# Decoder kernel: attention and feed-forward in one written order per engine

### Which function is being tuned?

```python
x = _layernorm(x + _L0_attn_ref(x, ...))          # 6 linear-attention layers, 128 tokens x 128
# _L0_xattn_ref(ctx, x): 16 heads of 8 columns, first causal on x, then on ctx
def _mha(q_in, kv_in, ...):
    scores = jnp.einsum('bhqd,bhkd->bhqk', q, k) / np.sqrt(DH)
    attn = jax.nn.softmax(scores, axis=-1)
    return jnp.einsum('bhqk,bhkd->bhqd', attn, v)...reshape(b, s, d) @ wo + bo
x1 = _layer_norm(_mha(x, x, causal) + x, sa_g, sa_bt)
y = _layer_norm(_mha(x1, ctx) + x1, ca_g, ca_bt)
h = jax.nn.relu(y @ f_w1 + f_b1) @ f_w2 + f_b2
x = _layernorm(x + _layer_norm(h + y, f_g, f_bt))
x = _layernorm(x + (jax.nn.relu(x @ w1 + b1) @ w2 + b2))   # expert 0, with gamma and beta
```

### What does the change do?

The block functions are gone: each of the five engines gets one written list of steps from the first scores to the end, with both batches mixed in it. The exponentials are issued in half strips (two heads), both batches' scores are made without waiting for the other's block, and each strip's copy out of PSUM is assigned by a table: DVE takes 11 copies and ACT 5 (before, 8 each). The feed-forward of batch 0 moves wholly behind the last weighted values of batch 1, and its matmuls stand between those of batch 1. The filler matmuls of this stretch are gone, as are the waits tied to whole blocks. The load of ACT's square-root table moves from before batch 1's first hidden layer to behind it. Cut to its core, and with the old block functions left out, since they stand above:

```diff
+PROBS_COPIED = (
+    (((True, 1), (False, 1), (True, 2), (True, 3)), ((True, 4), (False, 2), (True, 5), (True, 6))),
+    (((True, 1), (True, 2), (False, 1), (False, 2)), ((True, 3), (True, 4), (True, 5), (False, 3))),
+)
...
+    late(0)
...
+    score_max(0, SELF, 0)
+    next_features(1, SELF)
+    score_max(0, SELF, 1)
+    score_max(0, SELF, 2)
+    project_keys(1)
+    project_values(1)
+    score_max(0, SELF, 3)
+    probs_out(0, SELF, 0)
+    score_max(1, SELF, 0)
+    probs_out(0, SELF, 2)
+    probs_out(0, SELF, 3)
+    score_max(1, SELF, 1)
+    score_max(1, SELF, 2)
+    heads_reciprocal(0, SELF)
+    heads_out(0, SELF)
+    score_max(1, SELF, 3)
+    probs_out(1, SELF, 0)
+    statistics(0, N_SELF, tile(0, 1), s.O_done[0], 1)
+    aggregate(0, N_SELF)
+    probs_out(1, SELF, 1)
+    layer_norm(0, N_SELF, tile(0, 1), m.yn)
+    next_features(0, CROSS)
+    heads_reciprocal(1, SELF)
+    heads_out(1, SELF)
+    score_max(0, CROSS, 0)
+    score_max(0, CROSS, 1)
+    statistics(1, N_SELF, tile(1, 1), s.O_done[1], 1)
+    aggregate(1, N_SELF)
+    score_max(0, CROSS, 2)
+    layer_norm(1, N_SELF, tile(1, 1), m.yn)
+    probs_out(0, CROSS, 0)
+    next_features(1, CROSS)
+    score_max(0, CROSS, 3)
+    probs_out(0, CROSS, 2)
+    score_max(1, CROSS, 0)
+    score_max(1, CROSS, 1)
+    probs_out(0, CROSS, 3)
+    score_max(1, CROSS, 2)
+    score_max(1, CROSS, 3)
+    probs_out(1, CROSS, 0)
+    heads_reciprocal(0, CROSS)
+    heads_out(0, CROSS)
+    probs_out(1, CROSS, 1)
+    probs_out(1, CROSS, 2)
+    statistics(0, N_CROSS, tile(0, 1), s.O_done[0], 2)
+    aggregate(0, N_CROSS)
...
+    statistics(0, N_FFN, tile(0, 1), s.D_done[0], 1)
+    aggregate(0, N_FFN)
+    scale_forward(0, 0)
     join(0, 0)
-    block_norm(1, CROSS)
-    joined_moments(0, 0)
-    joined_norm(0, 0)
-    forward_moments(1, 0)
...
+    def softmax(b, t, r, half):
+
         act.wait_ge(s.max_done[b], STRIPS * t + r + 1)
-        for j in range(HS):
+        for j in (2 * half, 2 * half + 1):
             h = HS * r + j
             last = act.activation(m.prob[b][:, h, :], m.banks[b][:, r, P * j:P * j + P], ACT.Exp, bias=m.negmax[b][:, h:h + 1])
...
+    softmax(0, SELF, 0, 0)
+    softmax(0, SELF, 0, 1)
+    queries(1, SELF)
+    softmax(0, SELF, 1, 0)
+    softmax(0, SELF, 1, 1)
+    softmax(0, SELF, 2, 0)
+    softmax(0, SELF, 2, 1)
+    softmax(0, SELF, 3, 0)
+    softmax(0, SELF, 3, 1)
+    probs_out(0, SELF, 1)
+    softmax(1, SELF, 0, 0)
+    softmax(1, SELF, 0, 1)
+    weighted(0, SELF, 0)
+    weighted(0, SELF, 1)
+    softmax(1, SELF, 1, 0)
+    softmax(1, SELF, 1, 1)
+    softmax(1, SELF, 2, 0)
+    heads(0, SELF)
+    softmax(1, SELF, 2, 1)
+    softmax(1, SELF, 3, 0)
+    softmax(1, SELF, 3, 1)
+    probs_out(1, SELF, 2)
+    probs_out(1, SELF, 3)
+    weighted(1, SELF, 0)
+    weighted(1, SELF, 1)
+    queries(0, CROSS)
+    heads(1, SELF)
+    softmax(0, CROSS, 0, 0)
+    softmax(0, CROSS, 0, 1)
+    softmax(0, CROSS, 1, 0)
+    softmax(0, CROSS, 1, 1)
+    softmax(0, CROSS, 2, 0)
+    softmax(0, CROSS, 2, 1)
+    probs_out(0, CROSS, 1)
+    queries(1, CROSS)
+    softmax(0, CROSS, 3, 0)
+    softmax(0, CROSS, 3, 1)
+    weighted(0, CROSS, 0)
+    softmax(1, CROSS, 0, 0)
+    softmax(1, CROSS, 0, 1)
+    softmax(1, CROSS, 1, 0)
+    softmax(1, CROSS, 1, 1)
+    weighted(0, CROSS, 1)
+    softmax(1, CROSS, 2, 0)
+    softmax(1, CROSS, 2, 1)
+    softmax(1, CROSS, 3, 0)
+    softmax(1, CROSS, 3, 1)
+    heads(0, CROSS)
+    probs_out(1, CROSS, 3)
+    weighted(1, CROSS, 0)
+    weighted(1, CROSS, 1)
+    features(0, T_FFN, CROSS)
     heads(1, CROSS)
-    act.wait_ge(s.fill_set, 1)
-    act.activation(m.warm[:, :], m.fill[:, 0:1], ACT.Sqrt).then_inc(s.warm_done, 1)
+    relu(0, 0, 0)
+    relu(0, 0, 1)
+    relu(0, 0, 2)
...
+    def mask_base(b, r):
+
+        if r == 0:
+            pe.wait_ge(s.xT_ready[b], SELF + 1)
             pe.wait_ge(s.mask_set, 2)
             pe.wait_ge(s.ident_bf_set, 2)
-        for r in (0, 2, 3, 1):
-            if r == 1:
-                pe.wait_ge(s.qT_ready[b], t + 1)
-            if t == SELF:
-                pe.matmul(m.banks[b][:, r, :], m.ident_bf[:, :], m.mask[:, :, :], start=True, stop=False, skip_group_check=True)
...
+    def scores(b, t, half):
 
         pe.wait_ge(s.qT_ready[b], t + 1)
         if t == CROSS:
             pe.wait_ge(s.kT_cross_ready, HS * B)
-        for r in range(STRIPS):
+        else:
+            pe.wait_ge(s.kT_ready, b + 1)
+        for r in ((2 * half, 2 * half + 1) if (b, t) == (0, SELF) else range(STRIPS) if half == 0 else ()):
             rows = slice(STRIP * r, STRIP * r + STRIP)
...
-    def attention(b, t):
-
-        other, before = 1 - b, t if b else t - 1
-        if before < SELF:
-            keep_warm(1, 3, 4)
-            keep_warm(1, 3, 4)
-            keep_warm(1, 3, 4)
...
-        weighted(b, t, 3)
-
-    keep_warm(1, 3, 2)
...
+    attention_features(0, SELF)
+    outcome(1, DEPTH - 1)
+    attention_queries(0, SELF)
+    attention_keys(0)
+    attention_values(0)
+    mask_base(0, 0)
+    mask_base(0, 1)
+    scores(0, SELF, 0)
+    mask_base(0, 2)
+    attention_features(1, SELF)
+    mask_base(0, 3)
+    scores(0, SELF, 1)
+    attention_queries(1, SELF)
+    attention_keys(1)
+    mask_base(1, 0)
+    attention_values(1)
+    mask_base(1, 1)
+    probs(0, SELF, 0)
+    mask_base(1, 2)
+    mask_base(1, 3)
+    scores(1, SELF, 0)
+    probs(0, SELF, 1)
+    probs(0, SELF, 2)
+    probs(0, SELF, 3)
+    weighted(0, SELF, 0)
+    weighted(0, SELF, 1)
+    weighted(0, SELF, 2)
+    weighted(0, SELF, 3)
+    weighted_back(0, SELF, 0)
+    weighted_back(0, SELF, 1)
+    probs(1, SELF, 0)
+    heads_back(0, SELF)
+    attention_residual(0, SELF)
+    probs(1, SELF, 1)
+    attention_out(0, SELF)
+    weighted(1, SELF, 0)
+    probs(1, SELF, 2)
+    probs(1, SELF, 3)
+    weighted(1, SELF, 1)
+    attention_features(0, CROSS)
+    weighted(1, SELF, 2)
+    weighted(1, SELF, 3)
+    attention_queries(0, CROSS)
+    weighted_back(1, SELF, 0)
+    weighted_back(1, SELF, 1)
+    scores(0, CROSS, 0)
+    heads_back(1, SELF)
+    attention_residual(1, SELF)
+    attention_out(1, SELF)
+    probs(0, CROSS, 0)
+    attention_features(1, CROSS)
+    probs(0, CROSS, 1)
+    weighted(0, CROSS, 0)
+    attention_queries(1, CROSS)
+    probs(0, CROSS, 2)
+    weighted(0, CROSS, 1)
+    scores(1, CROSS, 0)
+    weighted(0, CROSS, 2)
+    probs(0, CROSS, 3)
+    weighted_back(0, CROSS, 0)
+    weighted(0, CROSS, 3)
+    probs(1, CROSS, 0)
+    weighted_back(0, CROSS, 1)
+    probs(1, CROSS, 1)
+    weighted(1, CROSS, 0)
+    heads_back(0, CROSS)
+    attention_residual(0, CROSS)
+    probs(1, CROSS, 2)
+    weighted(1, CROSS, 1)
+    probs(1, CROSS, 3)
+    attention_out(0, CROSS)
+    weighted(1, CROSS, 2)
+    weighted(1, CROSS, 3)
+    weighted_back(1, CROSS, 0)
+    weighted_back(1, CROSS, 1)
+    forward_features(0, 0)
     heads_back(1, CROSS)
-    keep_warm(1, 3, 2)
     attention_residual(1, CROSS)
+    forward_hidden(0, 0, 0)
     attention_out(1, CROSS)
-    keep_warm(1, 3, 8)
-    keep_warm(0, 3, 4)
+    forward_hidden(0, 0, 1)
+    forward_hidden(0, 0, 2)
+    forward_residual(0, 0)
+    forward_hidden(0, 0, 3)
+    forward_out(0, 0, 0)
+    forward_out(0, 0, 1)
+    forward_out(0, 0, 2)
+    forward_out(0, 0, 3)
     forward_features(1, 0)
-    keep_warm(0, 3, 3)
-    forward_hidden(1, 0)
-    keep_warm(0, 3, 0)
+    forward_hidden(1, 0, 0)
+    forward_hidden(1, 0, 1)
+    forward_hidden(1, 0, 2)
+    forward_hidden(1, 0, 3)
+    forward_residual(1, 0)
+    forward_out(1, 0, 0)
+    forward_out(1, 0, 1)
+    forward_out(1, 0, 2)
+    forward_out(1, 0, 3)
     forward_features(0, 1)
-    keep_warm(0, 3, 0)
-    forward_out(1, 0)
-    forward_hidden(0, 1)
-    keep_warm(1, 3, 0)
-    forward_out(0, 1)
-    keep_warm(1, 3, 0)
-    keep_warm(0, 3, 4)
-    keep_warm(1, 3, 0)
-    keep_warm(0, 3, 0)
+    forward_hidden(0, 1, 0)
+    forward_hidden(0, 1, 1)
+    forward_hidden(0, 1, 2)
+    forward_residual(0, 1)
...
```

More of the change, by code:

```diff
@@ L333, in gpsimd_program, with residual_base, first_late @@
     pool.tensor_tensor(m.shift[:, 1, :], m.row[:, 4 + R_BT, :], m.row[:, R_B2, :], ALU.add).then_inc(s.shift_set, 1)
-    for b in range(B):
+    def residual_base(b):
         pool.wait_ge(s.x1_ready[b], 1)
         pool.tensor_tensor(m.base[b][:, :], m.x1[b][:, :], m.row[:, R_BO, :], ALU.add).then_inc(s.base_ready[b], 1)
+    def first_late(b):
+        pool.wait_ge(s.x1_ready[b], 1)
         pool.tensor_tensor(m.late[b][:, :], m.x1[b][:, :], m.row[:, R_FBT, :], ALU.add).then_inc(s.late_ready[b], 1)
@@ L360, in rebase_joined @@
         pool.tensor_tensor(m.base[b][:, :], m.x2[b][:, :], m.row[:, 3 + R_B2, :], ALU.add).then_inc(s.base_ready[b], 1)
[L362 to L365, removed]
+    residual_base(0)
+    first_late(0)
+    first_late(1)
+    residual_base(1)
+    power2(0, N_SELF)
+    rebase(0, SELF)
+    power2(1, N_SELF)
+    rebase(1, SELF)
```

(258 more changed lines are left out.)

42 lines of the change are left out of this document (17 added, 25 removed).

### What did one profiled run look like?

One profiled execution on the slowest core, in us unless ns is written; L12 is line 12 of the kernel. 1 busy time (PEld: TensorE's weight loads), 2 busy tenths in 40 slices (PEclk: granted clock), 3 DMA queues, 4 the chain that ended last, 5 costly groups with the idle time before them and its releaser, 6 DMA issues.

```text
span 100.2 us, 1941 instructions; the slowest of 8 cores (99.8 to 100.2 us)
## 1 busy us (share of the span) xinstructions
PE 83.8 (84%) x637; PEld 60.8 (61%) x637; DVE 61.7 (62%) x210; ACT 61.0 (61%) x220; POOL 33.7 (34%) x90
## 2 busy tenths in 40 slices
PE   5978899999998989999999787967967989797800
PEld 3658667766786757873695255444535778595800
DVE  1266787767876778746763497289179426437481
ACT  2707646477574774650994499599769947362510
POOL 6656351472404654319200013005003203642500
PEclk9999999999999999999999999999999999999999
DMA  1539899950000000000000000000000000000001
GB/s 34 127 61 231 210 279 279 303 221 7 0 0 0 0 0 7 0 0 0 0 0 7 0 0 0 3 3 0 7 0 0 0 0 0 0 7 0 0 0 52
DMA packets 1894, 4.60 MB, mean 46 GB/s; under 512 B 214, under 2 KB 860, under 8 KB 1884
## 3 DMA queue, kind: packets, MB, share of 16 engines
q1 hardware_dynamic: 1728, 4.21, 15.6%
q10 hardware_dynamic: 156, 0.27, 0.7%
HBM read 4.34 MB, written 0.13 MB: 45 GB/s over the span
## 4 chain that ended last, share of the span: by engine, by line
PE 59%; DVE 19%; ACT 7%; issue 5%; DMA 4%; POOL 3%; SPq 0%; DVEq 0%; POOLq 0%
PE psum L822 20%; PE psum L819 8%; DMA own<-in_own 4%; PE psum L1024 4%; PE psum L893 3%; ACT ek L639 3%; PE psum L1005 3%; PE psum L1011 3%; PE psum L1033 3%; POOL rstd L344 3%; PE psum L1068 3%; DVE qw L447 3%; DVE stats L511 2%; PE psum L827 2%; PE psum L980 2%
## 5 line engine op out<-in xcount | busy, mean ns | idle before, releaser
L743 ACT ACTIVATE prob<-psum,negmax 128x128 f32<-128x128 f32 x64 | 17.3, 399 | 2.7 <-DVE negmax L526 2.5
L344 POOL TENSOR_TENSOR rstd<-mv,minus_half 128x1 f32<-128x1 f32 x9 | 5.0, 554 | 32.1 <-DVE mv L513 32.1
L526 DVE TENSOR_REDUCE negmax<-psum 128x4 f32<-128x512 f32 x16 | 10.4, 678 | 8.1 <-PE psum L1005 7.1
L262 POOL TENSOR_TENSOR rstd<-var,minus_half 128x1 f32<-128x1 f32 x12 | 6.6, 552 | 21.5 <-DVE var L398 21.5
L639 ACT ACTIVATE ek<-psum,nkmax 128x128 f32<-128x128 f32 x12 | 4.4, 368 | 11.4 <-DVE nkmax L418 11.4
L827 PE MATMUL psum<-fill 128*128 128x256 bf16 x63 | 10.0, 311 | 1.2 <-DVE fill L381 1.2
L1011 PE MATMUL psum<-ident,prob 128*128 128x128 f32 x64 | 9.6, 275 | 0.5 <-ACT prob L743 0.5
L827 PEld LDWEIGHTS psum<-fill 128*128 128x128 bf16 x63 | 6.9, 112 | 3.6 <-DVE fill L381 1.2
L1011 PEld LDWEIGHTS psum<-ident,prob 128*128 128x128 f32 x64 | 7.3, 141 | 1.2 <-ACT prob L743 1.2
L822 PE MATMUL psum<-hT,w_layer 128*128 128x128 f32 x48 | 7.3, 275 | 0.0
L822 PE MATMUL psum<-vT,ekT 128*128 128x128 f32 x24 | 5.8, 325 | 0.6
(11 more groups left out here) (139 smaller groups left out, 198.2 us busy)
## 6 DMA issues: line engine op xcount, KB each, us to landing
w<-in_w SPq DMA_DIRECT2D x2, 512.0 KB, 13.7
row<-in_rows SPq DMA_DIRECT2D x1, 896.0 KB, 12.7
w_layer<-in_w_layer SPq DMA_DIRECT2D x1, 768.0 KB, 8.3
w_layer<-in_w_layer SPq DMA_DIRECT2D x2, 256.0 KB, 3.3
w_att<-in_w_att SPq DMA_DIRECT2D x1, 512.0 KB, 10.6
w_layer<-in_w_layer ACTq DMA_DIRECT2D x1, 256.0 KB, 3.1
context<-in_context SPq DMA_DIRECT2D x1, 128.0 KB, 4.6
out<-result SPq DMA_DIRECT2D x2, 64.0 KB, 1.6
```

The costliest lines, as they stand in the source:

```text
L262: pool.tensor_tensor(m.rstd[b][:, :], m.var[b][:, 1:2], m.minus_half[:, :], ALU.pow).then_inc(s.rstd_done[b], 1)
L344: pool.tensor_tensor(m.rstd2[b][:, :], m.mv[b][:, 1:2], m.minus_half[:, :], ALU.pow).then_inc(s.rstd2_done[b], 1)
L526: dve.tensor_reduce(m.negmax[b][:, HS * r:HS * r + HS], m.banks[b][:, r, :].rearrange("p (j n) -> p j n", j=HS), AX.X, ALU.max, negate=Tru ...
L743: last = act.activation(m.prob[b][:, h, :], m.banks[b][:, r, P * j:P * j + P], ACT.Exp, bias=m.negmax[b][:, h:h + 1])
```

### What were the times without the change?

| what | value |
|---|---|
| median of the runs | 101.98 us (101.76 to 103.21) |
| profiled execution, its own time | 101.95 us |
| its span on the slowest core | 100.2 us (cores 99.8 to 100.2) |
| mean granted TensorE clock of the cores | 0.986 to 1.000 |
| busy over the span | PE 84%, DVE 62%, ACT 61%, POOL 34% |
| ACT busy in 58 to 74 us (16 us, nearly two blocks) | 3.92 + 2.69 + 3.76 + 2.70 = 13.07 us |
| DVE busy in the same stretch | 3.72 + 1.29 + 3.79 + 1.33 = 10.13 us |
| PE busy in 90 to 94 and in 94 to 98 us | 3.09 and 1.37 us |
| matmuls of the filler that keeps TensorE busy (L827) | 63 in all, 25 of them behind 50 us |

### Did it help?

Faster: a run takes 5.4% less time than it did.

The changed kernel takes 96.63 us (median of 96.50, 96.52, 96.75 and 98.27 us) against 101.92 us: ratio 0.946, 95% interval 0.942 to 0.949.

A forecast was written before the change was run, and what follows sets the result against it. The prediction took the hand-over between batches, not an engine, to bound the attention blocks. From 101.98 us it took 4.5 us for attention and 0.5 us for the tail, giving 97.0 us, range 94.6 to 100.4.

The forecast's parts named there:

- Attention is bound by the hand-over between batches and not by an engine: Four attention blocks: exponentials start about 8.4 us apart, with ACT busy only 13.07 and DVE 10.13 of 16 us.
- Batch 1 about 5 us behind batch 0: First attention block: batch 1's exponentials start about 5 us after batch 0's instead of 9.06 (4.25 exponentials, 0.60 strip copy).
- Batch 0 back after 14.5 us, batch 1 following 5.3 behind: Later attention blocks: batch 0 returns after 14.5 us instead of 17.47; last block's exponentials start 6 us earlier, near 67.5.
- 4.5 forecast: Attention's net gain: 6 us from earlier exponentials, less 1.5 us for in-order waits.
- the 1.5 us taken off for in-order waits: Attention: deduction of 1.5 us from the 6 us gain, for in-order waits of the finer lists.
- The three copies inside the gain, at 3 x 0.60 us of ACT's work: Attention: three strip copies leaving ACT, 3 x 0.60 us, counted inside the 6 us gain.
- The tail's net 0.5 us: Tail: batch 0's second feed-forward matmul leaves the chain, but interleaved feed-forwards return about as much; net gain 0.5 us.
- the 1.1 us that the prediction took off the chain: Tail: batch 0's second feed-forward matmul leaves the chain, 0.22 + 0.89 us.
- The strongest way to the other side, a lower clock in the thin tail: Tail without filler: lower clock doubles PE steps, costing about 6 us, 103.5 us; slower by over 2% had chance 0.09.

### Why was the prediction right?

**The main cause.** The kernel went from 101.92 to 96.63 us (ratio 0.946) because the two batches now overlap in attention: in one list per engine, batch 1's self exponentials start 5.33 us behind batch 0's instead of 9.06, and the last exponential ends 4.42 us earlier, of 5.57 us in all on a core whose clock stayed up through attention. The new lists with the strip copies still divided 8 to 8 took 99.62 us (ratio 0.971), 3.66 of the 5.57 us; the new division (11 on DVE, 5 on ACT) brings the other 1.91 us, and only together with the new lists, as in the old blocks it took 103.23 us (1.012). The old kernel with its first block alone in the new order took 101.43 us (0.989), and about half of that gain may be the 18 filler matmuls that went with it, since taking out the filler alone brought batch 0 back 0.46 us earlier. Within the new lists neither the missing filler nor the exponentials in half strips was tested by itself.

**Attention is bound by the hand-over between batches and not by an engine: right of the kernel before.** The prediction read steps of 8.4 us against 13.07 us of ACT work in 16 us. DVE's idle time before the score maxima fell from 7.1 to 2.6 us, and the steps within a stage (batch 0 to batch 1) shrank to 5.33 and 6.35 us. It left out PE, which was busy longer than ACT in the same stretch (13.25 of 16 us, none of it filler), though not all of it either. In the changed kernel an engine does become the limit for a while: on its slowest core ACT is busy for all of 50 to 54 us and all of 70 to 74 us.

**Batch 1 about 5 us behind batch 0: right.** It is 5.33 in the self stage.

**Batch 0 back after 14.5 us, batch 1 following 5.3 behind: too early by 0.91 and 1.05 us.** Measured 15.41 and 6.35. The last block's exponentials therefore start 4.04 us earlier, not 6. That the net came out, 4.5 forecast and 4.42 measured at the last exponential, is partly luck: the 1.5 us taken off for in-order waits had no row behind it and stood against 1.96 us missed, and the last block's exponentials then took 4.41 us instead of 4.79, which the prediction did not have.

**The three copies inside the gain, at 3 x 0.60 us of ACT's work: the size came near, the reason did not.** Moving them back to ACT cost 2.6% of the time before, 1.91 us on a core with an undisturbed clock. Putting the same load on ACT without the copies' dependences took 97.04 us (0.7%, 0.27 us there). The term is not load but overlap: two of the copies come due while ACT is wanted for the other batch's exponentials, and DVE can do them beside it; the third, behind the last exponential, added nothing. With the copies at 8 to 8, moving batch 1's first four cross exponentials in front of such a copy did not recover the loss (ratio 0.976 against 0.971, last exponential 0.13 us earlier), so ACT's order at that place is not the explanation. What part DVE's own list has in the 1.91 us, which changed with the copies, was not separated.

**The tail's net 0.5 us: the right sign, mis-sized.** Measured 1.15 us. The way from the last exponential to batch 1's attention output shrank from 5.8 to 4.7 us, which is the 1.1 us that the prediction took off the chain. The prediction expected about half of that back on the feed-forward's chain, and that did not come: the feed-forward behind it stayed at 14.1. The same move of batch 0's feed-forward in the old kernel shortened the first part alike and lengthened the second by 1.6 us (103.22 us, ratio 1.008). What in the finer lists saves those 1.6 us was not isolated.

**The strongest way to the other side, a lower clock in the thin tail: a real mechanism that the changed kernel escapes.** (Its sum is off by a little: 6 us on 97.0 are 103.0 us, not 103.5.) The kernel before with its filler removed took 103.74 us (ratio 1.010). Four of its eight cores had a lower granted clock in 86 to 90 us, one of them a mean of 0.59 of full speed behind a stretch of 4 us with PE busy for 1.48. In the changed kernel batch 0's feed-forward matmuls fill the tail (PE busy 3.25 of 4 us in 82 to 86), and the clock stayed at 1.00 on every core from 62 to 90 us. By the Trainium skill, "TensorE: Matmul & The Clock Gate", section "Part 1: The HAM clock gate", "the default state is throttled, and activity releases the throttle"; the runs agree as far as activity goes, with real work doing what the filler did. The stretch that the prediction named as thin, 94 to 98 us with 1.37 us of PE work, is not where the clock cost anything: behind 90 us the changed kernel has at most 0.17 us of it. What the prediction missed is that the filler also cost: on the four cores that kept their clock its removal gave 0.42 to 0.50 us.

### What carries over to other kernels?

When two independent chains share in-order engines and no engine is full, measure the distance between their starts against the work that the second has to wait for: the gap (here 9.06 us against 4.25 us of exponentials) is the room that interleaving has, and here 4.42 us were won. Divide the copies by which engine is free at the moment they come due, after the order is fixed; the same division in the old order made the kernel slower (ratio 1.012), as a copy came to stand before steps that the other batch waited for. Filler that keeps TensorE's clock up can go where real matmuls of the other chain take its place; where nothing took it, in the tail, the clock fell on four of eight cores.

### What was not expected of the hardware?

The granted clock falls on some cores and not on others that do the same work. In the changed kernel with copies divided 8 to 8 one core of eight fell to 0.50 (the lower level, 1.2 GHz) in 66 to 68 us. Windows of that core:

```profile
62.00:66.00 4.00, 2.75 (x18) 1.70 (x14) 3.51 (x9) 3.19 (x13) 1.24 (x3) 0.95 0.01 2
66.00:70.00 4.00, 4.00 (x33) 1.98 (x31) 1.27 (x3) 2.19 (x8) 0.23 (x1) 0.63 0.00 0
```

PE's longest wait ahead of the fall was 0.83 us, with PE busy 2.75 of 4 us; the span was 97.1 us against 95.8 to 96.5 on the others. In the changed kernel with three extra operations on ACT it was core 6, again 0.50 in 66 to 68 us, with 95.9 us against 94.2 to 95.3. From the first exponential to the last square root the two cores took 1.28 and 1.51 us more than core 0 of the same execution. Since the slowest core is the time, a stretch that loses the clock on one core in eight costs the whole kernel here at least the 0.6 us to the next slowest span. The changed kernel has the same thin stretch (PE 2.75 of 4 us in 62 to 66), and no core fell there in its profile.

A second one, of the changed kernel's own: a small POOL step can be the chain. Lines of its chain of waits in the tail:

```profile
80.64 0.46 POOL base L360
81.17 0.45 POOL base L362
81.63 0.52 POOL rstd L355
...
88.57 0.55 POOL rstd L355
89.12 0.43 POOL late L367
```

The sum with the bias row (`late(0)`), moved behind the power for batch 0's norm, stands on the chain with 0.43 us; in the kernel before nothing waited for it. The first two lines shown are the steps of `rebase(1, CROSS)`. They stand ahead of the power for batch 0's feed-forward norm; in the kernel before they stood behind it, and no such step is on its chain. No run tried either back in its old place.
